# TensorE takes the router logits ahead of the last group of attention values in slot 1 of each step

## The chip, the cores and the metric

The kernel runs on one core of a Trainium2 chip. The metric is the device time of one execution in microseconds (us). Its engines are TensorE (PE in the rows; PEld is its weight load), VectorE (DVE), ScalarE (ACT), GpSimd (POOL) and SyncE (SP, which only issues DMAs here).

## The reference

One transformer layer over 16 sequences of 256 tokens, width 128: attention with 16 heads of 8, then a dense gated feed-forward layer plus a mixture of 12 experts, of which each token takes two.

```python
x = x + attn(layernorm(x))          # q, k, v; rotary; causal softmax with the row maximum taken off; ctx @ Wo.T + bo
xf = layernorm(x)
ys = geglu(xf @ Ws1 + bs1) @ Ws2 + bs2
logits = (xf @ Wr + br) / 1.5       # 12 per token
top_val, top_idx = top_k(logits, 2); w = softmax(top_val)
yr = sum over the two experts of w * (geglu(xf @ We1[e] + be1[e]) @ We2[e] + be2[e])
x = x + ys + yr
```

## The kernel before

The kernel has two parts. The first runs attention and routing, one sequence per step, as a software pipeline that is written out by hand for every engine. The second runs the feed-forward layer and the experts and needs the routing of all tokens.

**A step.** Step `s` works on several sequences at once: scores, softmax and values of sequence `s` (`core`), the row maxima of sequence `s + 1` (`top`), the context, projection and second layer norm of sequence `s - 1` (`post`, `o`), the routing of sequence `s - 2` (`route`, `d`), and the projections of later ones (`early`, `front`). The steps run from -4 to 18; steps 3 to 11 are a hardware loop of three bodies with three steps in each, the others are unrolled. Logits and last values of a step meet in steps 2 to 16, so 15 times.

**Slots.** Each step has eight chunks of two heads. `scores_and_maxima(c)` puts the scores of chunk `c` into the PSUM tile `st` and a second copy, for the maxima of the next sequence, into `mx`; both end with a masking matmul (lines 1137 and 1141). VectorE takes the maxima from `mx` (`maxima(c)`, line 784), ScalarE takes the exponentials from `st` into `prob` (`exp(c)`, line 620). `scores_and_maxima(c)` waits for `maxima(c - 1)` and `exp(c - 1)`, as they read the tiles that it overwrites. What the source places behind chunk `c` on TensorE, up to the next chunk, is slot `c`.

**Slot 1 on TensorE.** `values(post, 3, o, po)` multiplies `prob` of the last group with `vaug` into `pv`: 8 matmuls in the program (16 rows in the trace), each on 18 columns of the array at one of four column places. `logits()` multiplies `x2T`, the transposed normed rows, with `w_r` into `tiny`: 2 matmuls (4 rows), the stationary operand 128 by 128. `max_rows(1, core, s)` transposes the maxima into `big` for ScalarE to copy to `mT`.

**Who waits for them.** The last matmul of the values raises `pv3`. ScalarE waits for it in `ctx_out(post, 1, o)` (line 627), which copies `pv` to `ctxT`; behind it in ScalarE's queue stand the copy `mT` (line 662), the normed rows `xn` (line 634) and `exp(2)`. TensorE needs `ctxT` in `context_back` (line 1220), in slot 2. The last matmul of the logits raises `lg_mm`. VectorE waits for it in `top_two` (line 869), between `maxima(1)` and `maxima(2)`, and takes the two largest and their gap there. The logits themselves wait for `x2T_ready`, the copy of `tiny` to `x2T` that ScalarE makes between `exp(0)` and `exp(1)` (line 649).

**The last steps.** Step 16 has no scores of its own. There, two halves of the feed-forward layer (`ffn_half`, line 1090) stand around slot 1, and ScalarE's queue is: copy `x2T`, `ffn_gelu(0, 0)`, the copy `ctxT` that waits for `pv3`, the exponential of the logit gap, `ffn_gelu(0, 1)`, `ffn_gelu(1, 0)`. Each change between exponential and gelu loads a table. `ffn_out(0)` on TensorE (line 1102) waits for what VectorE makes of the gelu.

Of the kernel before, what the change touches and what calls it, by code (L numbers as in the profile page):

```python
# [75 lines left out]
def wait(eng, sem, value):  # L76

    if isinstance(value, int) and value <= 0:
        return
    eng.wait_ge(sem, value)  # L80
# [14 lines left out]
def build(nc, io):  # L95
# [3 lines left out]
    def sem(name):  # L99
        if name not in sems:  # L100
            sems[name] = ctx.enter_context(nc.semaphore(name))
        return sems[name]
# [7 lines left out]
    with ctx:  # L110
# [968 lines left out]
        def _(pe):  # L1079
# [4 lines left out]
            def ffn_half(c, k):  # L1084

                for gate in (True, False):
                    wait(pe, sem(f"fgl{k}") if gate else sem(f"fact{k}"), c)
                    col = (FS if gate else 0) + k * P
                    x = x2T_all[:, c * FCH:(c + 1) * FCH] if isinstance(c, int) else x2T_all[:, bass.ds(c * FCH, FCH)]
                    mm((st if gate else mx)[:, k, :], ws1[:, col:col + P], x, start=True, stop=True).then_inc(sem(f"fg{k}" if gate else f"fa{k}"), 1)  # L1090
# [14 lines left out]
            def step(s, p, stat, early, front, top, core, post, route, send):  # L1105
# [3 lines left out]
                def corners(bank):  # L1109
                    return bank.rearrange("p (b c) -> p b c", c=P)[:, 0:3:2, :]  # L1110

                def scores_and_maxima(c):

                    g, pair = c // 2, c % 2
                    if core:
                        if c % 4 == 0:
                            wait(pe, sem(f"qm{c // 4}"), (s + 1) * 32)
                        wait(pe, sem("exp"), s * CHUNKS + c)
                    if top:  # L1120
                        if c < 2:
                            wait(pe, sem(f"kq{1 - pair}"), (m + 1) * KQ)
                        wait(pe, sem("nmax"), m * CHUNKS + c)
                    for kb in range(TB):
                        keys = slice(kb * P, (kb + 1) * P)
                        cols = slice(kb * S, kb * P + S)
                        for jj in range(2) if core else ():
                            j = 2 * pair + jj
                            rows = slice(j * HROWS, j * HROWS + MROWS)
                            mm(st[:, jj, cols], qk[rows, p, g, 1, keys], qk[rows, p, g, 0, kb * P:S], start=(kb == 0), stop=False)  # L1130
                        for jj in range(2) if top else ():
                            j = 2 * (1 - pair) + jj
                            rows = slice(j * HROWS, j * HROWS + KROWS)
                            mm(mx[:, jj, kb * P:kb * P + (kb + 1) * P], qk[rows, pm, g, 0, keys], qk[rows, pm, g, 1, 0:(kb + 1) * P], start=(kb == 0), stop=False)  # L1134
                    if top:
                        for jj in range(2):
                            i = mm(corners(mx[:, jj, :]), ident_b[:], mask_b[:, 1], start=False, stop=True)  # L1137
                        i.then_inc(sem("max"), 1)
                    if core:
                        for jj in range(2):  # L1140
                            i = mm(corners(st[:, jj, :]), ident_b[:], mask_b[:, 0], start=False, stop=True)  # L1141
                        i.then_inc(sem("st"), 1)

                def values(do, g, seq, buf):

                    if not do:
                        return
                    if g == 0:
                        wait(pe, sem("v_ready"), seq + 1)
                        wait(pe, sem("ctx1"), seq)  # L1150
                    if g == 2:
                        wait(pe, sem("ctx0"), seq + 1)
                    wait(pe, sem("exp"), seq * CHUNKS + 2 * g + 2)
                    pair, u = g // 2, g % 2
                    for kb in range(TB):
                        for j in range(HG):
                            w = vaug[:, buf, kb * (H // 2) + pair * HG + j, u * 2 * VCOLS:(u + 1) * 2 * VCOLS]
                            x = prob[:, (2 * g + j // 2) % 4, j % 2, kb * S:kb * P + S]
                            i = mm(pv[j * HROWS:j * HROWS + 2 * VCOLS, pair * S + kb * P:(pair + 1) * S], w, x,  # L1159
                                   start=(u == 0 and kb == 0), stop=(u == 1 and kb == TB - 1))  # L1160
                    i.then_inc(sem(f"pv{g}"), 1)
# [24 lines left out]
                def logits():  # L1186
                    if route:
                        wait(pe, sem("x2T_ready"), d + 1)
                        for t in range(TB):
                            i = mm(tiny[:, t * E:(t + 1) * E], x2T[:, t * P:(t + 1) * P], w_r[:], start=True, stop=True)  # L1190
                        i.then_inc(sem("lg_mm"), 1)

                def max_rows(half, do, seq):

                    if do:
                        wait(pe, sem(f"mp{half}_ready"), seq + 1)
                        if half == 0:
                            if front:
                                wait(pe, sem("v_ready"), n + 1)
                            elif core:  # L1200
                                wait(pe, sem("mT1_ready"), s + 1)
                        else:
                            if front:
                                wait(pe, sem("rope_done"), n * 2 + 2)
                            else:
                                wait(pe, sem("mT0_ready"), s + 1)
                        for t in range(TB):
                            i = tr(big[0:H, 1, t * P:(t + 1) * P].bitcast(F32R), mp[:, half, t, :], ident_r[:])
                        i.then_inc(sem(f"mT{half}_mm"), 1)
# [69 lines left out]
                if last(s):  # L1279
# [3 lines left out]
                    pe.wait_ge(sem("nmax"), B * CHUNKS)  # L1283
                    ffn_half(0, 0)
                scores_and_maxima(1)
                values(post, 3, o, po)
                logits()
                max_rows(1, core, s)
                if last(s):
                    ffn_half(0, 1)  # L1290
# [26 lines left out]
                project(0, early, e, p)  # L1317

            steps(pe, step)

# [142 lines left out]
```

## Time and profile before

| what | us |
|---|---|
| median of 3 runs | 618.03 |
| lowest and highest of them | 612.87, 620.93 |
| the profiled execution | 621.39 |
| its span, first to last instruction | 619.2 |
| mean granted clock of TensorE in it, as a share of 2.4 GHz | 0.925 |

The profiled execution is 2.2 us longer than its span and 3.4 us longer than the median. A row of a timeline gives the start, the duration, engine, line and operation, the tiles, how many instructions are merged in it, and in square brackets how long the engine had been idle before and what released it. "issue" there means that the profile shows no wait. The rows of TensorE overlap, since its matmuls are pipelined: what a group of them costs is read from its start to the start of the next group.

### The profile page before, as it was taken

To read this page: it belongs to the slowest core of one execution; us is meant where nothing else is said; L and a number is where in the kernel's file an instruction comes from. 1 tells how busy PE (TensorE), PEld (TensorE's weight loads), DVE (VectorE), ACT (ScalarE), POOL (GpSimd) and SP (SyncE) were. 2 spreads that over 40 slices of the span, in tenths; PEclk is the share of its full clock that TensorE was granted. 3 is DMA by queue.
4 is the path that set the end of the run, shared out by engine and by line. 5 is a ranking of instruction groups with operands and counts; after the bars stand their busy time and mean duration, and the time that the engine had idled before them with its cause. 6 is when DMAs were issued, how large, how long until landed. Compare 5 with 4: busy or idle time off the path is not lost. (4 is left out here: it accounts for less than half of the span.)

```text
span 619.2 us, 16604 instructions
## 1 busy us (share of the span) xinstructions
PE 513.9 (83%) x4582; PEld 385.5 (62%) x4583; DVE 424.0 (68%) x1147; ACT 313.1 (51%) x667; POOL 302.8 (49%) x511
## 2 busy tenths in 40 slices
PE   3574999999999999999888866979999999999910
PEld 2242566666666666666554434569999999999910
DVE  4353478888888888888442436758887887878815
ACT  2103366666666666666454424426666666666610
POOL 5323144767676766766254262433444444434435
PEclk9997699999999999999676897969999999999975
DMA  8129111221122222222100019611122122122147
GB/s 233 59 64 333 46 55 59 70 79 64 66 69 76 74 69 76 71 74 78 37 28 24 13 44 382 184 30 39 49 59 59 49 57 55 49 63 55 37 149 258
DMA packets 43221, 53.15 MB, mean 86 GB/s; under 512 B 7489, under 2 KB 35206, under 8 KB 42800
## 3 DMA queue, kind: packets, MB, share of 16 engines
q1 hardware_dynamic: 32992, 36.24, 18.6%
q0 software_dynamic: 4960, 13.82, 6.7%
q10 hardware_dynamic: 5232, 2.63, 1.5%
q8 instruction: 19, 0.31, 0.2%
q14 instruction: 18, 0.15, 0.1%
HBM read 26.04 MB, written 12.14 MB: 62 GB/s over the span
## 5 line engine op out<-in xcount | busy, mean ns | idle before, releaser
L620 ACT ACTIVATE prob<-st 128x768 f32<-128x768 f32 x128 | 103.9, 811 | 118.8 <-PE st L1141 116.1
L784 DVE TENSOR_REDUCE m<-mx 128x6 f32<-128x768 f32 x128 | 122.3, 955 | 56.8 <-PE mx L1137 52.0
L579 POOL DMA_INDIRECT ydram<-yo,xr x75 | 74.1, 988 | 108.4 <-ACT yo L741 105.6
L1130 PE MATMUL st<-qk 26*128 26x256 f32 (+1 forms) x512 | 60.4, 313 | 31.5 <-ACT prob L620 14.5
L1130 PEld LDWEIGHTS st<-qk 26*128 26x128 f32 x512 | 42.0, 197 | 63.8 <-DVE m L784 26.3
L1134 PE MATMUL mx<-qk 24*128 24x128 f32 (+1 forms) x512 | 68.5, 347 | 10.0 <-DMA qk<-hl 5.2
L482 POOL DMA_INDIRECT routed<-pay,pos_i x64 | 65.2, 1018 | 18.8 <-issue 17.7
L730 ACT ACTIVATE gl<-fgl 128x384 f32<-128x384 f32 x75 | 39.4, 525 | 52.0 <-DVE fgl L1053 52.0
L1374 PE MATMUL pv<-we,actT 128*128 x450 | 62.4, 275 | 1.2 <-ACT actT L734 1.2
L1374 PEld LDWEIGHTS pv<-we,actT 128*128 128x128 f32 x450 | 60.6, 191 | 1.7 <-issue 1.7
L1159 PE MATMUL pv<-prob,vaug 128*18 128x256 f32 (+1 forms) x1024 | 59.5, 354 | 0.0
L1137 PE MATMUL mx<-mask_b,ident_b 128*128 128x256 bf16 x256 | 53.6, 293 | 0.0
L1141 PE MATMUL st<-mask_b,ident_b 128*128 128x256 bf16 x256 | 51.9, 287 | 0.0
L1134 PEld LDWEIGHTS mx<-qk 24*128 24x128 f32 x512 | 41.4, 199 | 14.0 <-DVE m L784 7.4
L734 ACT COPY actT<-big 128x384 f32<-128x384 f32 x75 | 36.1, 481 | 17.1 <-PE big L1382 15.9
L1159 PEld LDWEIGHTS pv<-prob,vaug 128*18 128x18 f32 x1024 | 24.9, 102 | 28.1 <-issue 17.0
L1067 DVE TENSOR_TENSOR act<-fact,gl 128x384 f32<-128x384 f32 x75 | 41.1, 549 | 0.2
L1176 PE MATMUL big<-xnT,w_qkv 128*128 128x256 f32 x124 | 37.1, 427 | 1.5 <-ACT xnT L649 1.5
L1382 PE MATMUL big<-ident,act 128*128 128x128 f32 x225 | 37.7, 277 | 0.7 <-issue 0.2
L453 POOL TENSOR_TENSOR nm<-mv,neg_one 128x2 f32<-128x2 f32 x32 | 6.2, 195 | 64.0 <-DVE mv L805 63.4
L503 POOL TENSOR_TENSOR hl<-rope,hl 128x512 fp32r<-128x512 f32 x16 | 20.5, 1283 | 24.4 <-ACT hl L656 24.4
L1053 DVE TENSOR_TENSOR fgl<-mx,be_row 128x384 f32<-128x384 f32 x37 | 20.6, 558 | 16.7 <-PE mx L1362 16.7
(165 smaller groups left out, 1193.8 us busy)
## 6 DMA issues: line engine op xcount, KB each, us to landing
qk<-hl SPq DMA_DIRECT2D x192, 64.0 KB
xr<-routed SPq DMA_DIRECT2D x77, 65.0 KB, 1.8
we<-in_we POOLq DMA_DIRECT2D x1, 4608.0 KB, 17.2
be_row<-in_be SPq DMA_DIRECT2D x1, 4608.0 KB, 20.0
be_row<-ydram SPq DMA_DIRECT2D x16, 256.0 KB, 5.2
we<-in_we SPq DMA_DIRECT2D x1, 2304.0 KB, 8.4
x2T_all<-x2T SPq DMA_DIRECT2D x16, 128.0 KB, 2.1
out<-be_row ACTq DMA_DIRECT2D x8, 256.0 KB, 3.6
```

Source lines behind the costliest of these rows:

```text
L482: gp.indirect_dma_start(out=routed, out_offset=bass.IndirectOffsetOnAxis(ap=pos_i[:, p, i:i + 1], axis=0), in_=pay[:, p, i // 2, i % 2, :] ...
L579: gp.indirect_dma_start(out=ydram, out_offset=bass.IndirectOffsetOnAxis(ap=xr[:, k, D:D + 1].bitcast(U32), axis=0), in_=yo[:, k, :], in_of ...
L620: sc.activation(prob[:, c % 4], st[:, :, 0:PCOLS], ACT.Exp).then_inc(sem("exp"), 1)
L730: sc.activation(gl[:, u % 2, :], gb[:, u % 2, :], ACT.Gelu).then_inc(sem("gl_ready"), 1)
L784: ve.tensor_reduce(m3[:, c // 4, first:first + 2, :], mx[:, :, 0:3 * P].rearrange("p b (k c) -> p b k c", k=3), AX.X, ALU.max, negate=True ...
L1067: ve.tensor_tensor(out=act[:, k, :], in0=ab[:, k, :], in1=gl[:, k, :], op=ALU.mult).then_inc(sem("act_ready"), 1)
L1130: mm(st[:, jj, cols], qk[rows, p, g, 1, keys], qk[rows, p, g, 0, kb * P:S], start=(kb == 0), stop=False)
L1134: mm(mx[:, jj, kb * P:kb * P + (kb + 1) * P], qk[rows, pm, g, 0, keys], qk[rows, pm, g, 1, 0:(kb + 1) * P], start=(kb == 0), stop=False)
L1137: i = mm(corners(mx[:, jj, :]), ident_b[:], mask_b[:, 1], start=False, stop=True)
L1141: i = mm(corners(st[:, jj, :]), ident_b[:], mask_b[:, 0], start=False, stop=True)
L1159: i = mm(pv[j * HROWS:j * HROWS + 2 * VCOLS, pair * S + kb * P:(pair + 1) * S], w, x, start=(u == 0 and kb == 0), stop=(u == 1 and kb == T ...
L1374: x = mm(pv[:, 0:D], actT[:, k, j * P:(j + 1) * P], we2[:, bass.ds(e * FE + j * D, D)], start=(j == 0), stop=(j == JE - 1))
```

## The change

Two lines change places, in TensorE's program alone; the other engines have the same instructions in the same order.

```diff
                 scores_and_maxima(1)
+                logits()
                 values(post, 3, o, po)
-                logits()
                 max_rows(1, core, s)
                 if last(s):
                     ffn_half(0, 1)
```

TensorE's program in one step of the hardware loop, from the last masking matmul of chunk 1 to the wait of `max_rows` (L1159 are the values, L1190 the logits, L80 register work for a wait):

```order
 L1141 MATMUL st<-mask_b,ident_b 128x2x128 x2
-L80 REGISTER_ALU
-L1159 MATMUL pv<-prob,vaug 18x256 [waits exp]
-L1159 MATMUL pv<-prob,vaug 18x256 x3
-L1159 MATMUL pv<-prob,vaug 18x128 x4
 L1190 MATMUL tiny<-w_r,x2T 128x12 [waits x2T_ready]
 L1190 MATMUL tiny<-w_r,x2T 128x12
+L80 REGISTER_ALU
+L1159 MATMUL pv<-prob,vaug 18x256 [waits exp]
+L1159 MATMUL pv<-prob,vaug 18x256 x3
+L1159 MATMUL pv<-prob,vaug 18x128 x4
 L80 REGISTER_ALU [waits mp1_ready]
```

The values now stand between the logits and `max_rows`; nothing else of the step has moved.

TensorE's program in step 16, between the two halves of the feed-forward layer (L1090):

```order
 L1090 MATMUL mx<-x2T_all,ws 128x512
-L1159 MATMUL pv<-prob,vaug 18x256 [waits exp]
-L1159 MATMUL pv<-prob,vaug 18x256 x3
-L1159 MATMUL pv<-prob,vaug 18x128 x4
 L1190 MATMUL tiny<-w_r,x2T 128x12 [waits x2T_ready]
 L1190 MATMUL tiny<-w_r,x2T 128x12
+L1159 MATMUL pv<-prob,vaug 18x256 [waits exp]
+L1159 MATMUL pv<-prob,vaug 18x256 x3
+L1159 MATMUL pv<-prob,vaug 18x128 x4
 L1090 MATMUL st<-x2T_all,ws 128x512
```

The values, whose end releases ScalarE's copy `ctxT`, have moved behind the logits here too.

## Rows read from the trace of the kernel before

**Rows 1.** The page's head, and busy time by stretch (PE, PEld, DVE, ACT, POOL; clock)

```profile
span 619.2 us, 16604 instructions
...
200.00:250.00 50.00, 46.28 (x581) 31.33 (x580) 43.01 (x128) 31.56 (x60) 34.63 (x73) 1.00 0.20 69
...
318.00:343.00 25.00, 22.17 (x156) 11.93 (x154) 4.16 (x25) 11.51 (x21) 10.07 (x20) 0.59 0.09 28
```

**Rows 2.** Timeline of TensorE's matmuls in slot 1 of one step of the loop

```profile
214.37 0.38 PE L1141 MATMUL st<-mask_b,ident_b 128*128 128x256 bf16 x2
214.68 0.84 PE L1159 MATMUL pv<-prob,vaug 128*18 128x256 f32 x16
215.46 0.61 PE L1190 MATMUL tiny<-w_r,x2T 128*128 128x12 f32 x4
215.93 0.28 PE L1208 MATMUL big<-ident_r,mp 128*16 128x128 f32 x2
...
216.13 0.38 PE L1130 MATMUL st<-qk 26*128 26x256 f32 x2
```

**Rows 3.** The same step, weight loads of slots 1 and 2, and a mask

```profile
215.82 0.20 PEld L1208 LDWEIGHTS big<-ident_r,mp 128*16 128x16 f32 x2
...
216.79 0.38 PE L1141 MATMUL st<-mask_b,ident_b 128*128 128x256 bf16 x2
...
216.90 0.47 PEld L1220 LDWEIGHTS big<-ident,ctxT 128*128 128x128 f32 x4
...
217.54 0.56 PEld L1159 LDWEIGHTS pv<-prob,vaug 128*18 128x18 f32 x16 [0.17 <-issue]
218.31 0.19 PEld L1130 LDWEIGHTS st<-qk 26*128 26x128 f32 x2 [0.21 <-issue]
```

**Rows 4.** Weight loads in slot 1 of step 1, which has no logits

```profile
77.13 0.56 PEld L1159 LDWEIGHTS pv<-prob,vaug 128*18 128x18 f32 x16 [0.21 <-issue]
77.91 0.12 PEld L1208 LDWEIGHTS big<-ident_r,mp 128*16 128x16 f32 x2 [0.21 <-issue]
78.12 0.19 PEld L1130 LDWEIGHTS st<-qk 26*128 26x128 f32 x2
```

**Rows 5.** The step of rows 2: VectorE behind maxima(1), and the matmul before maxima(2)

```profile
216.11 0.18 DVE L869 TENSOR_TENSOR lg<-tiny,br_row 128x24 f32<-128x24 f32 x1 [0.58 <-PE tiny L1190]
...
216.56 0.39 PE L1137 MATMUL mx<-mask_b,ident_b 128*128 128x256 bf16 x2
...
216.99 0.96 DVE L784 TENSOR_REDUCE m<-mx 128x6 f32<-128x768 f32 x1
```

**Rows 6.** The logits' line over the whole run: who waited, us in total, times

```profile
  DVE lg L869: 24.4, 16
```

**Rows 7.** The step of rows 2: ScalarE from ctxT to exp(2)

```profile
215.60 0.37 ACT L627 COPY ctxT<-pv 128x256 f32<-128x256 f32 x1
216.32 0.36 ACT L662 CAST mT<-big 16x256 fp32r<-16x256 f32 x1 [0.35 <-PE big L1208]
216.59 0.49 ACT L634 ACTIVATE xn<-x_all,nmr,rs 128x128 f32 x1
217.21 0.81 ACT L620 ACTIVATE prob<-st 128x768 f32<-128x768 f32 x1
```

**Rows 8.** The step in which the copy x2T comes latest against the mask of chunk 1

```profile
144.81 0.37 ACT L649 COPY x2T<-tiny 128x256 f32<-128x256 f32 x1 [0.33 <-PE tiny L1183]
...
145.31 0.38 PE L1141 MATMUL st<-mask_b,ident_b 128*128 128x256 bf16 x2
```

**Rows 9.** Step 16: values, ctxT, a table load, and TensorE's wait behind the gelu

```profile
341.56 1.24 PE L1159 MATMUL pv<-prob,vaug 128*18 128x256 f32 x16
...
342.88 0.37 ACT L627 COPY ctxT<-pv 128x256 f32<-128x256 f32 x1 [0.89 <-PE pv L1159]
343.27 1.28 ACT L669 ACT_TABLE_LOAD   x1
...
347.77 2.02 PE L1102 MATMUL big<-ws,fact 128*128 128x128 f32 x16 [0.23 <-DVE fact L764]
```

## The prediction, made before the changed kernel ran

> **What bounds the kernel now.** I read the page's head and the busy time by stretch first [rows 1]. In the loop of steps no engine is full: in 50 us TensorE shows 46.28 us of work, VectorE 43.01, ScalarE 31.56, at the full clock of 2.4 GHz (1.00). So a step is set by waits from chunk to chunk, and I went to the timeline of the slots that the change touches. The question for slot 1 is which of three things ends it: TensorE's own queue, VectorE's maxima, or ScalarE's exponentials.
>
> It is TensorE's queue. From the masking matmul of chunk 1 to the first score of chunk 2 TensorE issues without a named wait: masks at 214.37, values at 214.68, logits at 215.46, the maxima's transposes, scores at 216.13 [rows 2]. What chunk 2 waits for is there earlier: ScalarE ends `exp(1)` at 215.60, where `ctxT` starts [rows 7], and VectorE ends `maxima(1)` at 215.53, for it had been idle for 0.58 us when `lg` began at 216.11 [rows 5]. Slot 2 is the same: its scores start after "issue" alone [rows 3]. So TensorE's time in slot 1, 216.13 - 214.37 = 1.76 us, is on the path, and a change of it is passed on through slot 2. The twelve full-clock steps with both operations show this pattern, and the 0.58 in each.
>
> **VectorE's wait.** The change brings the logits forward, so the obvious gain is VectorE's idle time: 24.4 us over 16 waits [rows 6]. I give it nothing. Behind `lg` the next large instruction is `maxima(2)`, and that starts at 216.99, when its input is complete: the masks of chunk 2 start at 216.56 and take 0.39, to 216.95 [rows 5]. With early logits `lg` starts behind `maxima(1)`, near 215.55, VectorE is through with the gap 0.88 us later (216.99 - 216.11), near 216.43, and then waits for the same masks. The idle time moves from `lg` to `maxima(2)`. The wait had a cover: TensorE's transposes and the scores of chunk 2.
>
> **TensorE's own time.** The order of the same instructions sets how often a group must wait for the one before it. Around the values there is such a pause on either side. The loads of the values start 0.17 us after the loads of the four transposes in slot 2 end [rows 3], and in step 1, without logits, the maxima's transposes start 0.21 us after the loads of the values end [rows 4]. Before: pause, values, pause, logits, transposes. After: logits, pause, values, pause, transposes. Two either way. In numbers, piece by piece:
>
> - masks to a full-width group: 216.90 - 216.79 = 0.11 us [rows 3];
> - that group of four to the values behind it: 217.54 - 216.90 = 0.64 us [rows 3]. The logits are four loads of full width too, but 12 columns move instead of 128; that shortens the end of their matmuls by some 0.01. Their loads go on until 0.52 us after the start where those of the transposes took 0.47, which may add 0.05. I take 0.66;
> - values to the maxima's transposes: 77.91 - 77.13 = 0.78 us [rows 4];
> - transposes to the scores: 78.12 - 77.91 = 0.21 us [rows 4].
>
> The sum is 1.76 us, against 1.76 before: nothing, to about 0.05. For the uncertainty I take +0.02 a step, 12 x 0.02 = 0.24. Steps 14 and 15 run with the clock mostly at half (mean 0.59 in the second stretch of [rows 1], where 0.50 is the level of 1.2 GHz); there the same pieces take about twice as long, and I put +0.08 on each, 0.16 in all. The lowest case is that logits pass to values without a pause, as logits pass to the transposes now: 215.82 - 215.46 = 0.36 instead of 0.66 [rows 2, 3], so -0.30. The highest is one pause more, +0.21. Over 12 steps these are -3.6 and +2.5 us, and with two steps at double price -4.8 and +3.4. I choose near zero, because the rows with a pause are the ones with the same neighbours.
>
> **ScalarE.** The values end later, and so does `ctxT`. After the masks they start at 214.37 + 0.11 + 0.66 = 215.14 instead of 214.68, and end (0.84 long) at 215.98; `ctxT` starts near 216.05 instead of 215.60. TensorE needs it for the transposes at 216.90 [rows 3]; it takes 0.37, so it has over 0.4 us to spare. Behind it stands `mT`, which waited 0.35 us for the maxima's transposes [rows 7] and starts at 216.32. ScalarE starts `xn` 0.27 after `mT`, and at that pace `mT` can start at 216.32 behind the later `ctxT` too. So `mT`, `xn` (ends at 217.08) and `exp(2)` at 217.21 slip by 0 to 0.1 us, and 0.13 lie free ahead of `exp(2)`. The 0.35 us are the cover; without them the 0.46 of delay would reach `exp(2)`. SyncE's transfers of `mT` and of the later rotary rows are queued behind these, moved by the same 0 to 0.1; GpSimd has nothing behind the values or the logits in this slot.
>
> **The logits' own wait.** They now stand directly behind the masks, without the values as cover. In the tightest full-clock step `x2T` is ready at 144.81 + 0.37 = 145.18, and the logits would start at 145.31 + 0.11 = 145.42 [rows 8]. It holds by 0.24 us: cost zero.
>
> **Step 16.** Here the order does matter. The scores are over, ScalarE waits 0.89 us for the values [rows 9], and behind `ctxT` it runs straight on into two table loads of 1.28 us and the gelu for which TensorE waits at 347.77 [rows 9]. The later values delay that chain, and the scatter of the last rows hangs on it. The price lies between the logits' own 0.36 us and twice 0.64 = 1.28, as the clock of this stretch is at half for most of it [rows 1] and full for the rest. The values take 1.24 us here [rows 9], between the 0.84 of full clock [rows 2] and twice that, so the clock rises while they run, and later values run faster: I take 0.5.
>
> **Sum.** 0.24 + 0.16 + 0.5 = +0.9 us. Against the profiled execution 621.39 + 0.9 = 622.3; against the median, from which that execution stands off by 3.4, 618.03 + 0.9 = 618.9.
>
> **The rivals.**
>
> One, the freed wait of VectorE is worth its length: 12 x 0.58 = 7.0 us and twice that in steps 14 and 15, 2.3; 618.0 - 9.3 = 608.7. For it speaks the sum of [rows 6]; against it, that `maxima(2)` starts with its input. Chance 0.04.
>
> Two, the transposes of the maxima need no pause behind the values: 12 x 0.21 + 2 x 0.42 = 3.4 us less, so 618.9 - 3.4 = 615.5. Only step 1 speaks against it, in the same order of groups, and clearly. Chance 0.04.
>
> Three, slower: the copy `x2T` comes behind the next exponential instead of ahead of it, or late for another reason, and TensorE stands at the logits with the values behind them. It decides from 0.24 us of lateness. A full exponential (0.81 in [rows 7]) would cost 0.81 - 0.24 = 0.57 a step at the least, and with half-clock steps 15 x 0.57 = 8.6: 627. To pass 2% it would have to be over 1.1 us late in every step. ScalarE's order is unchanged, with the copy ahead of `exp(1)`. Chance 0.03.
>
> Four, the slip on ScalarE is larger than its cover: with `ctxT` 0.3 later than I put it, `exp(2)` starts 0.2 to 0.3 late in 14 steps, 2.8 to 4.2 us, near 622. Against it, TensorE reaches the scores of chunk 3 only at 218.31, 0.29 after `exp(2)` ends, so most of it would be hidden. Chance 0.07.
>
> **How the numbers follow.** My forecast, no change beyond 1 or 2 us, has 0.82. All but the outermost cases lie inside 2%, which is about what a measurement of this kernel can tell from no change (605.7 and 630.4): faster 0.02, within 0.95, slower 0.03. The three runs shown differ by 8 us, from 5.2 below the median to 2.9 above, more than the change can do; the half-clock stretches near the end of attention can fall otherwise from run to run. So the range is the runs' own spread, widened a little by the bounds of -4.8 and +4: 612.5 to 624.
>
> **What would show it.** Right: from masks of chunk 1 to scores of chunk 2 within 0.1 of 1.76 us; `lg` right behind `maxima(1)` with no wait, and a wait of a few tenths for the masks ahead of `maxima(2)`; a pause of 0.2 us ahead of the values and of the maxima's transposes, none ahead of the logits; `ctxT` near 0.45 us later, waiting for the values, and `exp(2)` unmoved against the masks of chunk 2. The prediction is wrong if `maxima(2)` starts earlier against the scores of its chunk, if TensorE stands at the logits for `x2T`, or if the half-clock stretches before the end of attention go away or grow because the slots have moved.

## The result and the profile after

| | before | changed |
|---|---|---|
| median of 22 runs each, same chip | 619.33 us | 614.03 us |
| lowest and highest | 611.56, 623.17 | 610.50, 618.03 |
| the profiled execution | 621.39 | 610.58 |
| its span; mean granted clock | 619.2; 0.925 | 608.4; 0.947 |

The ratio is 0.9948 [0.9924, 0.9973], about 3 us faster, where I had forecast +0.9; the medians of all runs differ by 5.3. The interval leaves out every run that is over 1.5% above the fastest of its own kernel, which here drops the longest runs of the kernel before; where that matters I give all runs. The profiled execution is 2.1 us above the median for the kernel before and 3.5 below it for the changed one, so the two profiles differ by more than the kernels do.

TensorE in slot 1 of one step of the loop, the view of [rows 2] (columns as there):

```profile
212.82 0.38 PE L1141 MATMUL st<-mask_b,ident_b 128*128 128x256 bf16 x2
213.03 0.51 PE L1190 MATMUL tiny<-w_r,x2T 128*128 128x12 f32 x4
213.48 0.85 PE L1159 MATMUL pv<-prob,vaug 128*18 128x256 f32 x16
214.25 0.28 PE L1208 MATMUL big<-ident_r,mp 128*16 128x128 f32 x2
214.47 0.38 PE L1130 MATMUL st<-qk 26*128 26x256 f32 x2
```

Masks to scores take 214.47 - 212.82 = 1.65 us, where it was 1.76. In full-clock steps it is 1.65 or 1.66 (once 1.84, as the clock fell inside the slot), before it was 1.76 or 1.77 in all twelve. The weight loads show which piece shrank:

```profile
212.93 0.53 PEld L1190 LDWEIGHTS tiny<-w_r,x2T 128*128 128x128 f32 x4
213.48 0.56 PEld L1159 LDWEIGHTS pv<-prob,vaug 128*18 128x18 f32 x16
214.25 0.12 PEld L1208 LDWEIGHTS big<-ident_r,mp 128*16 128x16 f32 x2 [0.21 <-issue]
```

The logits start 0.11 behind the masks, the values 0.55 behind the logits (I had put 0.66), the transposes 0.77 behind the values, the scores 0.22 behind those. The logits' last load ends at 213.46 and the values' first starts at 213.48: almost no pause there. The 0.21 ahead of the transposes stayed. In the kernel before, the loads of the values and of the logits stood behind a pause each, in the step of [rows 2]:

```profile
214.68 0.56 PEld L1159 LDWEIGHTS pv<-prob,vaug 128*18 128x18 f32 x16 [0.21 <-issue]
215.46 0.52 PEld L1190 LDWEIGHTS tiny<-w_r,x2T 128*128 128x128 f32 x4 [0.21 <-issue]
```

So one of the two pauses around the values has all but gone, and the prediction's "two either way" does not hold. From start to start, the first group now follows the masks by 0.11 instead of 0.31, the logits' successor follows the logits by 0.55 instead of 0.36 (215.82 - 215.46), the group behind the values follows by 0.77 instead of 0.78, and the scores follow the transposes by 0.22 instead of 0.31: -0.11 in all.

VectorE and ScalarE in the same step, against [rows 5] and [rows 7]:

```profile
213.89 0.17 DVE L869 TENSOR_TENSOR lg<-tiny,br_row 128x24 f32<-128x24 f32 x1
214.45 0.16 DVE L879 TENSOR_TENSOR gap<-top 128x2 f32<-128x2 f32 x1
215.33 0.96 DVE L784 TENSOR_REDUCE m<-mx 128x6 f32<-128x768 f32 x1 [0.72 <-PE mx L1137]
...
214.47 0.37 ACT L627 COPY ctxT<-pv 128x256 f32<-128x256 f32 x1 [0.43 <-PE pv L1159]
...
215.55 0.81 ACT L620 ACTIVATE prob<-st 128x768 f32<-128x768 f32 x1
```

`lg` no longer waits and `maxima(2)` does, 0.72 us: the idle time moved to the next matmul group, as forecast. `ctxT` starts 1.65 behind the masks, 0.42 later than before (215.60 - 214.37 = 1.23). Over the whole run the answer to [rows 6] is now, for the three waits that are left:

```profile
  DVE lg L869: 12.5, 3
```

**Where the time went, step by step.** From the masks of chunk 1 of one step to those of the next (us, each from the start of its L1141 row):

| steps | before | changed |
|---|---|---|
| 2 to 3, 3 to 4, 4 to 5 | 16.87, 17.19, 17.42 | 16.76, 17.08, 17.30 |
| 5 to 6, 6 to 7 | 17.51, 17.18 | 18.29, 18.36 |
| 7 to 8, then on to 12 to 13 | 17.17, 17.20, 17.15, 17.16, 17.06, 16.73 | 17.05, 17.17, 17.11, 17.03, 17.00, 16.63 |
| 13 to 14, 14 to 15 | 17.21, 20.06 | 16.63, 16.13 |

Nine steps are shorter by 0.03 to 0.13. But steps 5 to 7 are 2.0 us longer, and steps 2 to 13 together went from 188.64 to 189.78. From step 13 to the copy `x2T` of step 16 it is 56.28 before and 48.30 after. So the 10.8 us between the two profiled spans are: 3.0 ahead of step 2, where nothing had changed yet; +1.1 in steps 2 to 13; -8.0 in steps 13 to 16; +0.4 inside step 16; -1.3 behind it. The large piece is in the last steps, and there the clock differs. Busy time by stretch (the last columns: granted clock, DMA share, GB/s), changed kernel:

```profile
160.00:165.00 5.00, 5.00 (x53) 3.29 (x52) 2.68 (x9) 3.06 (x6) 1.86 (x5) 0.66 0.14 47
...
296.00:310.00 14.00, 12.10 (x171) 8.15 (x171) 9.94 (x34) 7.01 (x14) 7.24 (x16) 1.00 0.11 34
...
310.00:333.00 23.00, 18.68 (x158) 11.08 (x161) 5.53 (x30) 12.81 (x22) 10.40 (x21) 0.78 0.09 31
```

The same view of the kernel before, for the stretch ahead of the second one in [rows 1]:

```profile
297.00:309.00 12.00, 10.82 (x86) 6.41 (x84) 5.44 (x15) 4.05 (x9) 2.87 (x6) 0.57 0.10 32
```

A mean of 0.57 over 12 us means 12 x (1 - 0.57) x 2 = 10.3 us at the half level of 1.2 GHz; [rows 1] adds 25 x 0.41 x 2 = 20.5. Together 30.8, against 23 x 0.22 x 2 = 10.1 after, in one profile of each. Half of the difference, 10 us, is the most that the clock can have cost; 8.0 is what steps 13 to 16 show.

**The longer step 5 to 6.** Its first scores wait for the rows `qk`, which SyncE's transfers (L360) bring. SyncE's group of eight issues and TensorE's wait, changed kernel:

```profile
146.28 6.77 SPq L360 DMA_DIRECT2D qk<-hl  x8
...
159.58 0.38 PE L1130 MATMUL st<-qk 26*128 26x256 f32 x2 [1.34 <-DMA qk<-hl]
```

The same two of before:

```profile
149.54 6.01 SPq L360 DMA_DIRECT2D qk<-hl  x8
...
162.16 0.39 PE L1130 MATMUL st<-qk 26*128 26x256 f32 x2 [0.46 <-DMA qk<-hl]
```

The eight issues took 6.77 instead of 6.01 us, all of the difference in the last of the eight (1.45 instead of 0.69), and the wait grew by 0.88 us. This recurs: in all eight profiles of kernels with the logits first in the loop that group takes 6.6 to 7.1 and the wait is 1.05 to 1.51; in the nine others it takes 6.0 and the wait is 0.26 to 0.59. Step 6 to 7 is a matter of the clock: behind that wait it falls to 0.66 for 5 us (160 to 165 above), in three of the eight profiles; there that step takes 18.3 to 18.4, in the other five 17.0 to 17.2.

### The profile page after: what moved, and what is told of

The parts are those of the page before. It is cut to its first block and busy times, and to the rows that moved or that the text cites. A ratio compares the mean times of both kernels' runs of the same rounds, so it can differ in the third digit from the quotient of the medians.

```text
span 608.4 us, 16604 instructions
## 1 busy us (share of the span) xinstructions
PE 501.0 (82%) x4582; PEld 380.3 (63%) x4583; DVE 424.5 (70%) x1147; ACT 311.7 (51%) x667; POOL 302.9 (50%) x511
## 5 line engine op out<-in xcount | busy, mean ns | idle before, releaser
L1130 PE MATMUL st<-qk 26*128 26x256 f32 (+1 forms) x512 | 58.2, 303 | 33.8 <-ACT prob L620 14.9
L1130 PEld LDWEIGHTS st<-qk 26*128 26x128 f32 x512 | 40.2, 188 | 64.7 <-DVE m L784 25.2
L1134 PE MATMUL mx<-qk 24*128 24x128 f32 (+1 forms) x512 | 66.9, 341 | 10.0 <-DMA qk<-hl 5.2
L1159 PE MATMUL pv<-prob,vaug 128*18 128x256 f32 (+1 forms) x1024 | 55.7, 336 | 0.0
L1137 PE MATMUL mx<-mask_b,ident_b 128*128 128x256 bf16 x256 | 52.8, 290 | 0.0
L1141 PE MATMUL st<-mask_b,ident_b 128*128 128x256 bf16 x256 | 50.1, 278 | 0.0
L1159 PEld LDWEIGHTS pv<-prob,vaug 128*18 128x18 f32 x1024 | 24.0, 98 | 21.2 <-issue 8.6
## 6 DMA issues: line engine op xcount, KB each, us to landing
we<-in_we POOLq DMA_DIRECT2D x1, 4608.0 KB, 18.3
```

## The experiments

Each kernel ran 12 times (one 6 times) beside 29 to 35 runs of the kernel before on the same chip, whose median stands behind "of".

**VectorE's release taken back.** The changed kernel, with `lg` made to wait for the values again:

```diff
+                        if post:
+                            wait(dve, sem("pv3"), d + 2)
                         ve.tensor_tensor(out=lg[:], ...)
```

> The new order on TensorE, but VectorE's top_two also waits for the values' signal pv3, so that it is released no earlier than before the change. Theory P (TensorE's pause between logits and values is gone, 1.65 us from masks of chunk 1 to scores of chunk 2 in place of 1.76): slot 1 stays at 1.65 us and the time stays within 1 us of the changed kernel's 614.0. Theory V (VectorE's earlier release is the gain): slot 1 goes back to 1.76 us or maxima(2) starts later against its masks, and the time goes back to that of the kernel before, near 618 to 619.

```profile
198.90 0.18 DVE L871 TENSOR_TENSOR lg<-tiny,br_row 128x24 f32<-128x24 f32 x1 [0.49 <-PE pv L1161]
199.77 0.96 DVE L784 TENSOR_REDUCE m<-mx 128x6 f32<-128x768 f32 x1
```

Measured: 614.51 of 616.91, ratio 0.999 [0.9953, 1.0027], slot 1 at 1.65. `lg` waits 0.49 again, and neither slot 1 nor the median goes back to the old value. The release of VectorE is worth nothing.

**The width of what moves.** `w_r` padded with zeros to 128 columns, so that the logits move 128 columns like the transposes of [rows 3], in the new order and in the old one:

```diff
-        w_r = asb("w_r", [P, E])
+        w_r = asb("w_r", [P, P])
...
-  i = mm(tiny[:, t * E:(t + 1) * E], x2T[:, t * P:(t + 1) * P], w_r[:], ...)
+  i = mm(tiny[:, t * P:(t + 1) * P], x2T[:, t * P:(t + 1) * P], w_r[:], ...)
```

> The new order, with the router weights padded to 128 columns, so that each logits matmul moves 128 columns in place of 12; the result is the same. Theory P: the loads of the values must now wait again for the matmuls ahead of them, as they do behind the transposes, so 0.17 us of pause come back there; masks to scores 1.75 us in place of 1.65. Theory V: no pause, 1.65 us as in the changed kernel, and a time like the changed kernel's.

> The old order with the same padded router weights. Theory P: masks to scores 1.76 us or up to 0.1 more, so that with wide logits the two orders are equal within 0.1 us in slot 1 and their times within 1 us of each other. Theory V: the new order stays 3 us ahead of this one.

New order, wide:

```profile
216.02 0.38 PE L1141 MATMUL st<-mask_b,ident_b 128*128 128x256 bf16 x2
216.24 0.61 PE L1190 MATMUL tiny<-w_r,x2T 128*128 128x128 f32 x4
216.78 0.85 PE L1159 MATMUL pv<-prob,vaug 128*18 128x256 f32 x16
217.56 0.28 PE L1208 MATMUL big<-ident_r,mp 128*16 128x128 f32 x2
217.77 0.38 PE L1130 MATMUL st<-qk 26*128 26x256 f32 x2
```

Old order, wide:

```profile
215.18 0.38 PE L1141 MATMUL st<-mask_b,ident_b 128*128 128x256 bf16 x2
215.49 0.85 PE L1159 MATMUL pv<-prob,vaug 128*18 128x256 f32 x16
216.27 0.71 PE L1190 MATMUL tiny<-w_r,x2T 128*128 128x128 f32 x4
...
217.03 0.38 PE L1130 MATMUL st<-qk 26*128 26x256 f32 x2
```

With 128 columns the values stand 0.65 behind the logits (the loads start 0.11 behind the masks and the values at 0.76), close to the 0.66 that I had taken; with 12 it is 0.55. So that term was mis-sized because I took it from a group with longer matmuls: the prediction put the effect of the 12 columns at 0.01, and it is 0.10. The pause ahead of the values' loads is 0.12 behind 128 columns here and 0.02 behind 12. The Trainium skill says that a switch of the tiling mode drains TensorE ("TensorEngine Tiling (Array Packing)", section Tiling Modes). The trace agrees in that a pause stands there, and the pause shrinks to 0.02 where the group before moves 12 columns. But the two orders still differ by 0.10 at both widths (1.75 and 1.85 wide; 1.65 and 1.76 narrow), so the width doesn't explain why the new order is the shorter one. The times were 615.84 and 616.66 of 616.91, ratios 0.9999 [0.9959, 1.0040] and 0.9998 [0.9958, 1.0038].

**Step 16 in the old order,** the other steps in the new one:

```diff
-                logits()
+                if not last(s):
+                    logits()
                 values(post, 3, o, po)
+                if last(s):
+                    logits()
```

> The new order in steps 2 to 15, the old one in step 16, where the later values delayed ScalarE's chain by 0.40 us in the profile (x2T to the first feed-forward output 9.42 us against 9.02). If that term of the prediction is real: 9.02 us again in the profile, and 0.4 us less than the changed kernel in the time, less than the rounds can tell. If not: 9.4 us again.

ScalarE's `x2T` and `ctxT` of step 16, in this kernel:

```profile
335.46 0.37 ACT L649 COPY x2T<-tiny 128x256 f32<-128x256 f32 x1 [0.75 <-PE tiny L1183]
339.46 0.37 ACT L627 COPY ctxT<-pv 128x256 f32<-128x256 f32 x1 [0.32 <-PE pv L1159]
```

In the changed kernel, with TensorE's first matmul behind the gelu:

```profile
328.89 0.37 ACT L649 COPY x2T<-tiny 128x256 f32<-128x256 f32 x1 [0.58 <-PE tiny L1183]
333.42 0.37 ACT L627 COPY ctxT<-pv 128x256 f32<-128x256 f32 x1 [0.92 <-PE pv L1159]
338.31 2.02 PE L1102 MATMUL big<-ws,fact 128*128 128x128 f32 x16 [0.67 <-DVE fact L764]
```

From `x2T` to `ctxT` it is 4.00 against 4.53, and to L1102 8.89 against 9.42; before it was 4.13 and 9.02 (from `x2T` at 338.75 to [rows 9]). The term of step 16 is real, 0.4 to 0.5, at the clock of these three profiles (means of 0.81 to 0.84 from `x2T` to L1102). The time was 615.79 of 616.91, ratio 0.9984 [0.9947, 1.0022]: 0.4 us is less than it can show.

**The logits behind the maxima's transposes,** and the same with `top_two` and `logit_gap` moved behind `maxima(2)` on VectorE:

```diff
-                logits()
                 values(post, 3, o, po)
                 max_rows(1, core, s)
+                logits()
```

> Slot 1 in the order values, transposes of the maxima, logits. Theory Q, formed after the first runs (what the old order paid for is the first weight load of the logits, 128 columns wide, which nothing covers when it stands directly behind the values; behind masks or transposes it is covered): masks to scores 1.65 us as in the changed kernel, although the values stand first again. Theory P (the pause ahead of the values is what the change saves): 1.76 us, as in the kernel before. By either theory VectorE gets the logits 0.3 us later than before the change, and maxima(2) may start up to 0.4 us late, which the next slots would pass on: a time between 614 and 622.

> The same order on TensorE, with VectorE's two largest and their gap behind maxima(2) in place of ahead of it, so that nobody waits for late logits. Theory Q: slot 1 at 1.65 us, maxima(2) at its masks, and with the old place of the values in step 16 a time 0.3 to 0.5 us below the changed kernel's, near 613.6. Theory P: 1.76 us and a time like the kernel before.

```profile
196.13 0.38 PE L1141 MATMUL st<-mask_b,ident_b 128*128 128x256 bf16 x2
196.44 0.85 PE L1159 MATMUL pv<-prob,vaug 128*18 128x256 f32 x16
197.22 0.29 PE L1208 MATMUL big<-ident_r,mp 128*16 128x128 f32 x2
197.34 0.56 PE L1190 MATMUL tiny<-w_r,x2T 128*128 128x12 f32 x4
197.83 0.38 PE L1130 MATMUL st<-qk 26*128 26x256 f32 x2
```

Slot 1 takes 1.70, between the two orders and what either theory wanted. In step 1, without logits, it takes 75.22 - 73.92 = 1.30 in the changed kernel, so the logits add 0.46 behind the values, 0.40 behind the transposes, 0.35 behind the masks. My reading is that the first load of a 128-column weight (0.11 from the masks to it) is hidden while the group before still runs, and lies open where that group has to drain first. It fits the three orders and both widths; it was argued from them and not shown by itself. The times were 617.61 of 618.63, 1.0017 [0.9979, 1.0055], and 620.51, 0.9972 [0.9920, 1.0024]; the second one's profile is at half clock for 17 us from 317 on. Neither can be told from the kernel before, though slot 1 is shorter by 0.05 in both; when VectorE reads the logits differs in both too.

**Which steps carry the gain.** The new order in steps 14 and 15 alone, in steps 2 to 13 alone, and the changed kernel once more, all of 618.40 (`new_order` is the one line that differs, `s in (14, 15)` or its opposite):

```diff
+                new_order = isinstance(s, int) and s in (14, 15)
+                if new_order:
+                    logits()
                 values(post, 3, o, po)
+                if not new_order:
+                    logits()
```

> The new order in steps 14 and 15 alone, the last two with scores, where the stretches at half clock lie; all other steps as before. Theory C in the form that the first runs suggest (in the new order the half-clock stretch of step 15 is left sooner, 6.8 us in place of 17): most of the gain comes from here; runs above 618 us, nearly half of those of the kernel before, become rare, and the median lies 2 to 3 us below the kernel before. Rival (the 0.11 us of each full-clock step is the gain and the rest is chance): 0.2 to 0.4 us below the kernel before, with as many runs above 618.

> The new order in steps 2 to 13, the old one in steps 14 to 16. Theory C: 12 x 0.11 = 1.3 us below the kernel before, runs above 618 us as frequent as before, and a half-clock stretch of more than 10 us in step 15 where the profiled run is a long one. Rival: the whole 3 us, as in the changed kernel, and few runs above 618.

> The changed kernel once more, for runs on the same chip as the two partial ones. Median 613 to 616, at most 1 of 10 runs above 618; half-clock stretches in steps 14 and 15 of 3 to 14 us together.

| new order in | median | all runs | over 618 us | ratio |
|---|---|---|---|---|
| steps 14, 15 | 614.07 | 611.79 to 620.82 | 2 of 12 | 1.0011 [0.9970, 1.0052] |
| steps 2 to 13 | 616.81 | six 610.9 to 613.8, six 619.8 to 625.2 | 6 of 12 | 0.9960 [0.9909, 1.0012] |
| all (again) | 616.33 | 611.29 to 618.72 | 1 of 12 | 0.9979 [0.9939, 1.0019] |

The clock in the last steps, new order in 14 and 15 alone (profiled at 612.09):

```profile
311.00:328.00 17.00, 13.42 (x130) 8.24 (x129) 4.16 (x25) 8.79 (x16) 8.01 (x15) 0.80 0.08 26
```

In 2 to 13 alone (profiled at 620.30):

```profile
315.00:341.00 26.00, 23.07 (x157) 12.73 (x157) 4.36 (x27) 12.03 (x22) 10.39 (x21) 0.54 0.08 27
```

17 x 0.20 x 2 = 6.8 us at half clock against 26 x 0.46 x 2 = 23.9; a short run is set against a long one here. The runs of the kernel before fall into two groups too: of all 150 of them 76 are over 618 us, 620.8 in the mean, and the mean of all is 617.8; the changed kernel has 2 of 34 there and a mean of 614.6. Among the runs under 618 the two are alike, 614.64 (74 runs) and 614.36 (32). So what the new order does is to make the long runs rare. The repeat's median is just above the 613 to 616 that I had expected, and its own ratio can't be told from no change.

2 of 12 against 6 of 12 would be too few to name the steps. The kernels without extra matmuls, taken together, do name them: with the new order in step 14, in step 15 or in both, 11 of 106 runs are over 618 us (the changed kernel, the late `lg`, the wide new order, the old step 16, and the kernels of 14 and 15, of 14 and of 15); with the old order in both steps, 86 of 174 (the kernel before, the wide old order, the kernel of 2 to 13).

The length of slot 1 doesn't seem to be what counts there. The wide new order has a slot 1 of 1.75, as long as before, and 1 of 12 runs over 618 us; the two kernels with the logits behind the transposes have a shorter one, 1.70, and 12 of 24. With so few runs, this speaks for the order and does not settle it.

The profiles tie the long runs to the clock. Busy time from the masks of chunk 1 of step 13 to the copy `x2T` of step 16, for the kernel before, the changed one, and the old order with wide logits (granted clocks 0.76, 0.93 and 1.00):

```profile
282.47:338.75 56.28, 48.37 (x490) 30.12 (x488) 27.43 (x96) 26.86 (x50) 25.48 (x54) 0.76 0.12 38
...
280.59:328.89 48.30, 39.87 (x490) 26.33 (x488) 27.16 (x96) 26.56 (x49) 25.22 (x53) 0.93 0.14 45
...
283.62:330.02 46.40, 37.76 (x490) 24.65 (x488) 27.48 (x96) 26.83 (x50) 25.21 (x53) 1.00 0.14 46
```

In all 17 profiles of this case the length of this stretch follows the clock: 46.1 to 46.4 us with none of it at half clock (four profiles), 48.3 to 49.0 with about 7 us (four), 50.3 to 52.5 with 10 to 14 (five), 52.8 to 56.3 with 20 to 27 (four). The last four are the four profiled executions over 620 us. The third row is the old order in every step, at 612.79 us: the old order does not force the half clock there, its runs are long more often.

**The new order in one of the two steps,** 14 or 15 (`s == 14`, `s == 15` in the line above):

> The new order in step 14 alone. If the long half-clock stretch of step 15 is decided by what TensorE does in step 14: median near 615, few of the runs above 618 us. If by step 15 itself: as the kernel before, median near 618 and 4 to 7 of 12 runs above 618.

> The new order in step 15 alone. If the long stretch is decided in step 15: median near 615, at most 2 of 12 runs above 618 us, and a half-clock stretch of at most 10 us there in the profile. If in step 14: as the kernel before.

Measured: 615.57 of 618.19 with 3 of 12 over 618, ratio 1.0035 [0.9993, 1.0078], and 615.43 with 1 of 12, 1.0014 [0.9975, 1.0054]. Both have fewer long runs than the 16 of 29 of the kernel before beside them, and twelve runs don't tell the two apart.

**The clock held up by other means.** Step 13 lacks one part of the projections of later sequences (slot 7), steps 14 and 15 lack all three (slots 0, 3 and 7). Both orders, with two matmuls of a projection's size, whose result nobody reads, at each of these seven places; and the old order with them in step 15 alone:

```diff
+                def filler(missing, name, value):
+                    if core and missing:
+                        wait(pe, sem(name), value)
+                        for h in range(2):
+                            mm(big[:, 1, 0:S], w_qkv[:, h * D:(h + 1) * D], w_qkv[:, 2 * D:2 * D + S], ...)
...
+                filler(not front, 'mT0_ready', s + 1)
```

> The kernel before, with two extra matmuls of the size of a projection in each of the slots 0, 3 and 7 of the last attention steps (13 to 15), where the projections have run out; their result is read by nobody. It asks whether the spread between runs, and the part of the 3.2 us that slot 1 doesn't explain, come from the stretches at half clock near the end of attention. Theory C (they do): these stretches are gone or shorter in the profile, the runs lie closer together, and the two filled kernels differ by 1 to 1.5 us alone. Rival: the stretches stay, or they go and the filled kernels still differ by 3 us or more.

> The changed kernel with the same extra matmuls. Theory C: 1 to 1.5 us below the filled kernel of before. Rival: 3 us or more below it.

> The old order everywhere, with the extra projection-sized matmuls in step 15 alone. If what the long stretch needs is a step 15 with little work for TensorE: no stretch of over 10 us in step 15, at most 2 of 12 runs above 618, median 612 to 615, although the order is the old one. If it is the order itself: as the kernel before.

Old order, filled:

```profile
290.00:333.00 43.00, 39.86 (x455) 26.72 (x452) 23.78 (x83) 25.10 (x45) 23.47 (x49) 1.00 0.14 45
```

New order, filled:

```profile
288.00:330.00 42.00, 39.17 (x449) 26.56 (x449) 22.45 (x80) 24.43 (x44) 23.03 (x50) 1.00 0.14 46
```

Old order, filled in step 15 alone:

```profile
316.00:334.00 18.00, 16.06 (x159) 10.19 (x155) 5.48 (x27) 10.39 (x19) 8.28 (x20) 0.91 0.08 24
```

With more work on TensorE the clock stays at 1.00 through the last steps, and the old order takes 611.17 of 618.63 (608.95 to 614.78), ratio 0.9922 [0.9886, 0.9957]; the new one 610.33, 0.9908 [0.9873, 0.9944]. Filled in step 15 alone it takes 615.09 of 618.19 with 2 of 12 over 618, 0.9991 [0.9947, 1.0036]; no stretch of over 10 us is left in step 15, as expected, but the one of step 14 stays (0.57 from 297 to 309). With the clock held, the orders differ by 0.64 in the mean of 12 runs each, with a standard error of 0.66: no difference that this shows, and less than the 1 to 1.5 that I had expected. The traces of that pair say the same: steps 2 to 15 take 221.67 and 221.21, so -0.46, and step 16 gives back 0.09, not the 0.4 of above. From `x2T` to L1102 it is 7.62 in the old order and 7.71 in the new one, at the full clock:

```profile
331.70 0.37 ACT L649 COPY x2T<-tiny 128x256 f32<-128x256 f32 x1 [0.58 <-PE tiny L1183]
339.32 2.02 PE L1102 MATMUL big<-ws,fact 128*128 128x128 f32 x16 [0.47 <-DVE fact L764]
...
328.15 0.37 ACT L649 COPY x2T<-tiny 128x256 f32<-128x256 f32 x1 [0.58 <-PE tiny L1183]
335.86 2.02 PE L1102 MATMUL big<-ws,fact 128*128 128x128 f32 x16 [0.67 <-DVE fact L764]
```

"TensorE: Matmul & The Clock Gate" of the Trainium skill, Part 1, says that the throttled clock is the default and activity releases it, and that where it changes varies from run to run. The traces agree: with the extra matmuls the granted clock is 1.00 from 290 to 330 us, without them it is 0.57 and 0.59 in two stretches there, and the runs of the kernel before lie between 609.8 and 625.4 us.

**A faster version.** The new order except in step 16, with the filling:

> The best version so far: the new order with the old one in step 16, and the extra matmuls of the filled kernels in steps 13 to 15. The filled changed kernel had a median of 610.3; with 0.4 to 0.5 us less in step 16, near 609.9; x2T of step 16 to the first feed-forward output 8.9 to 9.0 us where that of the changed kernel is 9.4, unless the clock there differs.

```profile
288.00:330.00 42.00, 38.98 (x445) 26.15 (x445) 22.71 (x81) 24.41 (x45) 22.85 (x49) 1.00 0.14 45
```

609.53 of 618.40 (606.38 to 610.98, 6 runs), ratio 0.9888 [0.9827, 0.9949]. It beats both kernels. Against the filled new order (mean 610.45) its mean of 609.30 is 1.15 lower with a standard error of 0.78, on six runs: no difference that this shows. From `x2T` to the first feed-forward output it takes 7.62, as the clock is full there, so by the filled pair the old order in step 16 saves 0.1 and not the 0.4 to 0.5 that I had expected.

## Why the prediction was wrong

The sum was +0.9; measured is about -3. Its steps in turn:

- *Slot 1 sets the pace, and TensorE's queue sets slot 1*: right. Where nothing else comes in, a step is shorter by up to 0.13 where slot 1 lost 0.11.
- *VectorE's freed wait is worth nothing*: right. `maxima(2)` waits 0.72 for its masks, and taking the release back changed neither slot 1 nor the time (ratio 0.999).
- *"Two either way", and "that group of four to the values behind it", 0.66*: mis-sized. The pause ahead of the values went from 0.21 to 0.02, and the term is 0.55, with 128 columns 0.65. I had put the effect of the 12 columns at 0.01; it is 0.10. So 12 x 0.02 = +0.24 should have been 12 x -0.11 = -1.3.
- *No change elsewhere, transfers moved by 0 to 0.1*: wrong at one place. The issue group in step 5 takes 0.76 longer and step 6's first scores wait 0.88 longer, and every profile with the logits first in the loop shows this. It gives back most of the -1.3.
- *ScalarE*: right. `ctxT` +0.42 where I put 0.45, `exp(2)` 0.42 behind the start of its masks both before (217.21 - 216.79) and after.
- *No pause saved ahead of the maxima's transposes (rival two) and no wait for `x2T` (rival three)*: right at full clock; the 0.21 stayed, and the logits follow the masks by 0.11.
- *Step 16 +0.5*: +0.40 at the clock of the two profiles, near the forecast; 0.09 at full clock.
- *Steps 14 and 15 "+0.08 on each"*: this is the step that failed and carries the result. I took the half-clock stretches as given and priced two slots inside them. Even there slot 1 got shorter, from 3.13 to 2.93 in step 15. And the stretches are not given: 30.8 us at half clock in the profile before, 10.1 after, and steps 13 to 16 are 8.0 us shorter. The prediction named this as what could overturn it, and gave it no price and no chance of its own.

With these sizes the edit itself, without the clock, comes to an estimated -1.3 + 0.9 and 0.1 to 0.4 in step 16, near 0, as the filled pair shows. That this is near the forecast is luck: two misses, -1.3 and +0.9, cancel. It is luck too that 614.03 lies between 612.5 and 624, as that range was made from the spread of the runs and not from the sum. The 3 us come from the clock in the last steps. Three findings show it: the long runs are rare wherever step 14 or 15 has the new order (11 of 106 against 86 of 174), the time of steps 13 to 16 follows the half clock in all 17 profiles, and the old order reaches 611 us, with no difference between the orders left, once TensorE has more work there. **Open:** why the new order makes the half clock shorter or rarer. The few runs that separate the two speak for the order of the work in slot 1 rather than for its length. Open too is what makes SyncE's eighth issue longer.

## What to carry to other kernels

Before pricing an edit of tenths of a us, look at all runs of the kernel, not at the median: two groups of runs some 6 us apart, with a half-clock stretch in the profile, are worth more than the edit, and the edit may change how often a run falls into the longer one. Where the stretch lies in steps that lack part of the usual work, matmuls that nobody reads are a cheap test, and here a gain of 7 us. The price of a handover between two matmul groups is to be taken from neighbours with the same number of moving columns, and the place of a group matters by itself: here the logits cost 0.35 us behind the masks and 0.46 behind the values.

## What was not expected of the hardware

- Unread matmuls in three steps shortened the kernel from 618.63 to 611.17 us; the granted clock stayed at 1.00 there, where it was 0.57 and 0.59 in two stretches of the profile before.
- The change of two neighbouring groups on TensorE made one DMA issue on SyncE, some 10 us later in step 5, longer by 0.6 to 1.1 us, in eight profiles of eight; in the nine others it stayed at 0.69.
- Behind matmuls of 12 moving columns the values' loads follow after 0.02 us; behind 128 columns it is 0.12 at the same place, 0.17 in slot 2 [rows 3], and behind the masks 0.21.
